# One transfer per half tile from sixteen DRAM copies, and 37 of 47 chunks in two parts

## Chip, cores and metric

The kernel runs on the eight cores of one Trainium2 chip, each on 256 of the 2048 samples, without exchange between them. The metric is the device time of the slowest core in microseconds.

## What is computed

A recommender tower: 39 embedding rows of 16 numbers per sample, three layers of products of the embeddings with the layer before, contracted with learnt weights, then sums over the 16 and three dense layers. Cut to what matters:

```python
e = stack([tbl_i[ids[:, i]] for i in range(39)], axis=1)          # B x 39 x 16
h = e
for i in range(3):
    Wr = Ws[i].reshape(39, h.shape[1], 128)
    out = relu(einsum('bfd,bgd,fgs->bsd', e, h, Wr) + bs[i])
    h, direct = (out[:, :64], out[:, 64:]) if i < 2 else (None, out)
z = concatenate(directs, axis=1).sum(-1)                          # B x 256
h = relu(concatenate([z, dense_ctx], 1) @ W_top1 + b_top1)
y = relu(h @ W_top2 + b_top2) @ W_top3
```

All of it is float32.

## The kernel before

**Tiles and chunks.** A core's 256 samples are nine tiles: seven of 32 samples, and a half tile of 16 at either end. Columns are sample x 16, so a full tile has 512 columns. Each layer's contraction runs over pairs (f, g) in chunks of up to 128 rows: 7 chunks in layer 0 (117 rows each, symmetric pairs folded), 20 in layers 1 and 2. For each chunk VectorE multiplies a tile of embeddings, x, with the layer before, h (broadcast over the chunks), and TensorE contracts the product z with the weights into PSUM: 47 chunks a tile.

**PLAN** (lines 70 to 77) cuts each layer into units of one to four chunks and gives each a kind. A "full" unit is contracted as float32. A "pool" or "own" unit is split: ScalarE rounds the product to a high part (`round_z`), the low part is product minus high part (`make_lo`, on GpSimd for "pool", on VectorE for "own"), and TensorE does three cheaper matmuls a chunk (high x weight high, high x weight low, low x weight high). "own" products lie in PSUM, in one buffer. The first chunk of layers 1 and 2 needs one matmul less. The weights are split in the same way at the start (`weight_hi` on ScalarE, `weights_lo` on VectorE). Before, 29 chunks are split: 19 "pool", 10 "own".

**Order.** VectorE runs layer 1 of tile j, layer 0 of tile j+1, layer 2 of tile j; layer 2 waits for h2, ScalarE's result of layer 1 (`finish1`). The low part of a unit is contracted three units behind its high part (`contractions`). The order on every engine is written out by hand.

**How x gets to its place.** GpSimd gathers embedding rows (ten gathers a full tile, three tiles ahead). SyncE stores them to DRAM, `x_rows`, transposed in 64-byte pieces: 39 rows of a tile, and the first 20 again behind them (the wrap), so that windows can run past the end (`store_fields`, line 422). From there SyncE loads, for each tile, the base (three transfers), the shifted windows of layer 0, `x_pairs` (six), and `x_wide` for layers 1 and 2: per chunk, partitions 0 to 63 hold one row of x and 64 to 127 another. `load_wide` (line 451) makes that with two transfers of 64 partitions each, every partition reading the same stretch of DRAM, and one more for chunk 0. `x_wide` has three buffers of half a tile. Tile 0 loads in four pieces.

SyncE's program in the steady state (lines 509 to 524), in order: wait for layer 0's products of tile j, wait for the stores of j+1, `load_base(j+1)`, `load_pairs(j+1)`; wait until layer 2 of j-1 has used its first half, `load_half(j, 1)`; wait for the end of layer 2 of j-1, `load_half(j+1, 0)`; `store_fields(j+2)`. All of it goes out on one queue.

At the start SyncE issues the ids, the loads of W0 and its mirror (line 471 on), W1 and a part of W2 (`load_weights`, lines 483 and 487, in 512-byte rows), the biases (495), the stores of tile 0, the rest of W2, and then x of tile 0. The raw weights are staged in buffers that x and z use later.

Of the kernel before, what the change touches and what calls it, by code (L numbers as in the profile page):

```python
# [58 lines left out]
WIDE_CHUNKS = PAIRED + 1  # L59

# [92 lines left out]
W2_FIRST = units(2)[W2_FIRST_UNITS[-1]][2]  # L153
# [77 lines left out]
STORES = [len(store_parts(j)) for j in range(TILES)]  # L231


def build(nc, t):
    with ExitStack() as ctx:
# [148 lines left out]

        @block.gpsimd
# [31 lines left out]
        def _(sp):  # L417
            def dram(j, row, pattern):

                return bass.AP(x_rows.tensor, X_ROWS * DIM * FIRST_ROW[j] + row * COLS[j], pattern)  # L420

            def store_fields(j):


                if j:
                    sp.wait_ge(gathered[j % AHEAD], 16 * in_slot(j, LATER_GATHERS))
                for row, g, gathers, fields in store_parts(j):
                    if j == 0:
                        for i in range(g, g + gathers):
                            sp.wait_ge(first_gathered[i], 16)  # L430
                    n = fields * TILE_ROWS[j]
                    src = rows[0:n, j % AHEAD, g * DIM:(g + gathers) * DIM].rearrange("p (f d) -> p f d", d=DIM)
                    sp.dma_start(dram(j, row, [[DIM, n], [GATHER_FIELDS[j] * COLS[j], gathers], [1, DIM]]), src  # L433
                                 ).then_inc(x_stored[j % AHEAD], 16)
# [35 lines left out]
            sp.wait_ge(pad_zero, 1)  # L470
            sp.dma_start(w_raw[0][0:PAIR_ROWS, :, :], t["W0"].rearrange("c r s -> r c s")).then_inc(w_loaded[0], 16)
            mirror = t["W0_mirror"].rearrange("c r s -> r c s")
            for g in range(1, PAIR_GROUPS):
                part = slice(g * FIELDS, (g + 1) * FIELDS)
                sp.dma_start(w0_mirror[part, 0, :], mirror[part, 0, :]).then_inc(w_loaded[0], 16)
            sp.dma_start(w0_mirror[0:PAIR_ROWS, 1:PAIR_CHUNKS, :],
                          mirror[:, 1:PAIR_CHUNKS, :]).then_inc(w_loaded[0], 16)

            def load_weights(layer, c0, c1):

                src = t[f"W{layer}"]
                if c0 == 0:
                    sp.dma_start(w_raw[layer][:, 0, :], bass.AP(src.tensor, (FIELDS - 1) * HALF * P,
                                                                [[0, 2], [P, HALF], [1, P]])).then_inc(w_loaded[layer], 16)
                    c0 = 1
                for half in range(2):
                    sp.dma_start(w_raw[layer][half * HALF:(half + 1) * HALF, c0:c1, :],  # L487
                                 bass.AP(src.tensor, (half * PAIRED + c0 - 1) * HALF * P,
                                         [[P, HALF], [HALF * P, c1 - c0], [1, P]])
                                 ).then_inc(w2_rest_loaded if c0 == W2_FIRST else w_loaded[layer], 16)  # L490

            load_weights(1, 0, WIDE_CHUNKS)
            load_weights(2, 0, W2_FIRST)
            for b, src in ((b0, t["b0"]), (b1, t["b1"]), (b2, t["b2"])):
                sp.dma_start(b[:, :], src.rearrange("(p o) -> p o", o=1)).then_inc(biases_loaded, 16)
            store_fields(0)
            load_weights(2, W2_FIRST, WIDE_CHUNKS)
# [427 lines left out]
```

## Time and profile before

| | us |
|---|---|
| median of 3 runs | 437.69 (437.14 to 439.51) |
| profiled execution | 438.32 |
| its span, slowest core (core 1) | 436.8 |
| spans of the other cores | 409.6 to 433.6 |
| TensorE busy, core 1 | 334.7 (77%) |
| VectorE busy | 281.1 (64%) |
| GpSimd busy | 259.2 (59%) |
| ScalarE busy | 181.8 (42%) |
| chain that ended last: DMA, TensorE, SyncE's queue | 39%, 31%, 14% |

The profile is of one execution, on its slowest core. Busy shares are means over a head, nine tiles and a tail; the stretch views below separate them. The mean granted TensorE clock was 0.92 on cores 0 to 3 and 0.89 on cores 4 to 7.

### The profile page before, as it was taken

To read this page: it belongs to the slowest core of one execution; us is meant where nothing else is said; L and a number is where in the kernel's file an instruction comes from. 1 tells how busy PE (TensorE), PEld (TensorE's weight loads), DVE (VectorE), ACT (ScalarE), POOL (GpSimd) and SP (SyncE) were. 2 spreads that over 40 slices of the span, in tenths; PEclk is the share of its full clock that TensorE was granted. 3 is DMA by queue.
4 is the path that set the end of the run, shared out by engine and by line. 5 is a ranking of instruction groups with operands and counts; after the bars stand their busy time and mean duration, and the time that the engine had idled before them with its cause. 6 is when DMAs were issued, how large, how long until landed. Compare 5 with 4: busy or idle time off the path is not lost.

```text
span 436.8 us, 4805 instructions; the slowest of 8 cores (409.6 to 436.8 us)
## 1 busy us (share of the span) xinstructions
PE 334.7 (77%) x1183; PEld 224.3 (51%) x1183; DVE 281.1 (64%) x301; ACT 181.8 (42%) x260; POOL 259.2 (59%) x181
## 2 busy tenths in 40 slices
PE   0004573299769935999699989949997999989997
PEld 0002463165545613565466555626665666656896
DVE  0220282376749807895879599929896899699430
ACT  0320051154426503563455358404852556374332
POOL 5871023277738914797569789917775476566330
PEclk9999557589689975999699999988999999999897
DMA  6814878997795999499969986997899489621000
GB/s 125 143 16 88 179 137 145 174 221 138 166 200 113 196 204 189 93 217 197 191 122 214 197 163 149 204 195 127 198 208 202 94 194 197 144 65 38 2 0 2
DMA packets 36088, 63.85 MB, mean 146 GB/s; under 512 B 20390, under 2 KB 29536, under 8 KB 33322
## 3 DMA queue, kind: packets, MB, share of 16 engines
q1 hardware_dynamic: 33501, 62.88, 70.3%
q0 software_dynamic: 2560, 0.66, 2.6%
q8 instruction: 11, 0.18, 0.2%
q14 instruction: 16, 0.13, 0.1%
HBM read 62.56 MB, written 0.97 MB: 145 GB/s over the span
## 4 chain that ended last, share of the span: by engine, by line
DMA 39%; PE 31%; SPq 14%; DVE 6%; issue 6%; ACT 3%; POOL 1%; DVEq 0%; ACTq 0%; POOLq 0%
DMA x_wide<-x_rows 24%; DMA x_rows<-embedding_rows 15%; PE bank L687 11%; PE bank L676 10%; PE bank L660 6%; DVE z_pool L590 3%; SPq L458 3%; SPq L487 3%; SPq L448 2%; DVE z_full L590 2%; SPq L433 2%; PE bank L710 2%; ACT z_hi_pool L783 1%; PE bank L722 1%; SPq L430 1%
## 5 line engine op out<-in xcount | busy, mean ns | idle before, releaser
L376 POOL TENSOR_TENSOR z_lo_pool<-z_pool,z_hi_pool 128x1024 fp32r<-128x1024 f32 (+2 forms) x87 | 171.4, 1980 | 87.2 <-ACT z_hi_pool L783 71.5
L783 ACT ACTIVATE z_hi_pool<-z_pool 128x1024 fp32r<-128x1024 f32 (+4 forms) x98 | 83.4, 860 | 139.0 <-DVE z_pool L590 135.6
L687 PE MATMUL bank<-z_full,w_full 128*128 128x512 f32 (+4 forms) x318 | 133.8, 557 | 0.0
L590 DVE TENSOR_TENSOR z_pool<-x_wide,bank 128x1024 f32<-128x1024 f32 (+2 forms) x90 | 84.0, 950 | 56.3 <-DMA x_wide<-x_rows 42.6
L676 PE MATMUL bank<-z_hi_pool,w_hi 128*128 128x512 f32 (+3 forms) x160 | 75.0, 473 | 40.5 <-ACT z_hi_pool L783 40.5
L391 POOL DMA_INDIRECT embedding_rows<-in_tables,table_row x80 | 76.8, 960 | 41.5 <-DVE z_lo_pool L376 25.7
L687 PEld LDWEIGHTS bank<-z_full,w_full 128*128 128x128 f32 (+2 forms) x318 | 61.5, 196 | 46.6 <-issue 41.4
L590 DVE TENSOR_TENSOR z_full<-x_wide,bank 128x1536 f32<-128x1536 f32 (+5 forms) x45 | 70.5, 1566 | 3.9 <-PE bank L687 3.9
L676 PE MATMUL bank<-z_hi_pool,w_lo 128*128 128x512 f32 (+3 forms) x160 | 62.8, 396 | 0.0
L676 PEld LDWEIGHTS bank<-z_hi_pool,w_hi 128*128 128x128 f32 (+1 forms) x160 | 32.5, 203 | 57.3 <-issue 52.6
L660 PE MATMUL bank<-z_lo_pool,w_hi 128*128 128x512 f32 (+3 forms) x160 | 58.8, 440 | 0.0
L783 ACT ACTIVATE z_hi_own<-z_own 128x1024 fp32r<-128x1024 f32 (+4 forms) x53 | 42.8, 807 | 22.8 <-DVE z_own L590 20.1
L376 DVE TENSOR_TENSOR z_lo_own<-z_own,z_hi_own 128x1024 fp32r<-128x1024 f32 (+4 forms) x44 | 44.4, 1009 | 1.3 <-ACT z_hi_own L783 1.0
L590 DVE TENSOR_TENSOR z_own<-x_wide,bank 128x1024 f32<-128x1024 f32 (+2 forms) x45 | 41.0, 911 | 5.5 <-ACT bank L790 5.5
L676 PE MATMUL bank<-z_hi_own,w_hi 128*128 128x512 f32 (+3 forms) x79 | 31.8, 406 | 12.4 <-ACT z_hi_own L783 12.3
L660 PEld LDWEIGHTS bank<-z_lo_pool,w_hi 128*128 128x128 f32 (+1 forms) x160 | 30.8, 198 | 14.3 <-issue 10.2
L676 PEld LDWEIGHTS bank<-z_hi_pool,w_lo 128*128 128x128 f32 (+1 forms) x160 | 33.1, 207 | 9.2 <-issue 4.8
L790 ACT ACTIVATE bank<-bank,b 64x512 f32<-64x512 f32 (+1 forms) x36 | 21.7, 602 | 35.2 <-PE bank L660 23.1
L740 PE MATMUL bank<-z_pool 117*128 117x256 f32 x10 | 4.6, 647 | 34.6 <-issue 34.6
L676 PE MATMUL bank<-z_hi_own,w_lo 128*128 128x512 f32 (+3 forms) x79 | 31.1, 397 | 0.0
L590 DVE TENSOR_TENSOR z_full<-x_pairs,bank 117x1536 f32<-117x1536 f32 (+2 forms) x11 | 15.4, 1407 | 22.4 <-DMA x_pairs<-x_rows 22.4
L376 POOL TENSOR_TENSOR z_hi_pool<-z_pool,z_hi_pool 64x512 fp32r<-64x512 f32 (+1 forms) x9 | 10.4, 1152 | 31.5 <-ACT z_hi_pool L783 31.5
(49 smaller groups left out, 225.0 us busy)
## 6 DMA issues: line engine op xcount, KB each, us to landing
x_wide<-x_rows SPq DMA_DIRECT2D x14, 1280.0 KB
x_wide<-x_rows SPq DMA_DIRECT2D x14, 1152.0 KB
x_pairs<-x_rows SPq DMA_DIRECT2D x21, 390.0 KB
x_pairs<-x_rows SPq DMA_DIRECT2D x21, 156.0 KB
x_wide<-x_rows SPq DMA_DIRECT2D x2, 1216.0 KB
x_wide<-x_rows SPq DMA_DIRECT2D x9, 256.0 KB, 8.6
x_wide<-x_rows SPq DMA_DIRECT2D x6, 320.0 KB, 10.9
x_base<-x_rows SPq DMA_DIRECT2D x21, 78.0 KB
```

The source lines that it names most:

```text
L376: eng.tensor_tensor(lo[r], z_of(kind, n)[r, m, cols], hi[r].bitcast(F32), ALU.subtract).then_inc(lo_made[kind], 1)
L391: pool.indirect_dma_start(out=rows[:, j % AHEAD, g * DIM:(g + 1) * DIM], out_offset=None, in_=t["tables"], in_offset=bass.IndirectOffsetOn ...
L433: sp.dma_start(dram(j, row, [[DIM, n], [GATHER_FIELDS[j] * COLS[j], gathers], [1, DIM]]), src).then_inc(x_stored[j % AHEAD], 16)
L448: sp.dma_start(chunks_of(x_pairs, j, c0, c1)[g * FIELDS:(g + 1) * FIELDS], window(j, shift(0, g), [[COLS[j], FIELDS]], c0, c1)).then_inc(d ...
L458: sp.dma_start(wide_of(j, c0, c1)[half * HALF:(half + 1) * HALF], window(j, half * PAIRED - 1, [[0, HALF]], c0, c1)).then_inc(done, 16)
L487: sp.dma_start(w_raw[layer][half * HALF:(half + 1) * HALF, c0:c1, :], bass.AP(src.tensor, (half * PAIRED + c0 - 1) * HALF * P, [[P, HALF], ...
L590: nc.vector.tensor_tensor(out, fields, by, ALU.mult).then_inc(made[kind], 1)
L660: ins = nc.tensor.matmul(acc[:, cols], w_of[r, w, :], z[r, c - c0, :], start=False, stop=(final and c == c1 - 1))
L676: nc.tensor.matmul(acc[:, cols], part[layer][r, w, :], z_hi[kind][r, n % HI_RING[kind], c - c0, cols], start=(c == 0 and part is w_hi), st ...
L687: ins = nc.tensor.matmul(acc[:, cols], w_of, z_full[r, n % FULL_RING, c - c0, cols], start=(c == 0), stop=(final and c == c1 - 1))
L783: nc.scalar.activation(z_hi[kind][r, n % HI_RING[kind], m, 0:COLS[j]], z_of(kind, n)[r, m, 0:COLS[j]], ACT.Copy).then_inc(hi_made[kind], 1)
L790: nc.scalar.activation(out, acc[part, cols], ACT.Relu, bias=bias[part, :]).then_inc(done, 1)
```

## The change

The weights' layout is made on the host: each of W0, its mirror, W1 and W2 comes as one contiguous row per partition. Their loads and the biases' move from SyncE to ScalarE's queue, at the head of its program; ScalarE also issues the two wrap stores of tile 0, behind the rounding of W0. The split of W2's load into a first part and a rest is gone.

For every later tile the wrap is no longer stored from SBUF but copied in DRAM, and sixteen copies of the tile's wide rows are made in DRAM (`copy_rows`): eight with the low half's rows, eight with the high half's. `load_half` is then one transfer of 128 partitions, of which each eight read one copy. The copies stand on SyncE ahead of the wait for layer 0's products, and `load_pairs` waits for them. Tile 0 is loaded as before.

The plan splits 37 chunks instead of 29: 22 "pool" in 12 units (19 in 11 before), 15 "own" in 10 units (10 in 6), and 10 "full" (18). Units a tile: 26 (23).

```diff
@@ PLAN
-    ((1, "own"), (2, "pool"), (2, "pool"), (2, "own"), (3, "full"), (2, "pool"), (1, "pool"), (2, "own"),
-     (4, "full"), (1, "pool")),
-    ((1, "pool"), (2, "pool"), (1, "full"), (2, "pool"), (1, "own"), (3, "full"), (2, "pool"), (2, "own"),
-     (4, "full"), (2, "pool")),
+    ((1, "own"), (2, "pool"), (2, "own"), (2, "pool"), (1, "own"), (2, "pool"),
+     (2, "own"), (2, "pool"), (3, "full"), (2, "pool"), (1, "own")),
+    ((1, "pool"), (2, "own"), (1, "full"), (2, "pool"), (2, "own"), (2, "pool"),
+     (1, "own"), (2, "pool"), (3, "full"), (2, "pool"), (1, "own"), (1, "pool")),
@@ sync
+            def copy_rows(j):
+
+                def copies(first, n, c0, chunks):
+                    return bass.AP(x_copies.tensor, (j * COPIES + first) * WIDE_CHUNKS * TILE + c0 * COLS[j],
+                                   [[WIDE_CHUNKS * TILE, n], [1, chunks * COLS[j]]])
+
+                sp.dma_start(dram(j, FIELDS, [[1, WRAP * COLS[j]]]),
+                             dram(j, 0, [[1, WRAP * COLS[j]]])).then_inc(x_copied, 16)
+                for half in range(2):
+                    sp.dma_start(copies(half * COPIES // 2, COPIES // 2, 1, PAIRED),
+                                 dram(j, half * PAIRED, [[0, COPIES // 2], [1, PAIRED * COLS[j]]])
+                                 ).then_inc(x_copied, 16)
+                sp.dma_start(copies(0, COPIES, 0, 1),
+                             dram(j, FIELDS - 1, [[0, COPIES], [1, COLS[j]]])).then_inc(x_copied, 16)
...
             def load_half(j, half):
                 c0, c1 = half * HALF_CHUNKS, WIDE_CHUNKS if half or j == LAST else HALF_CHUNKS
-                load_wide(j, c0, c1, wide_loaded[wide_place(j, c0) % WIDE_RING])
+                src = bass.AP(x_copies.tensor, j * COPIES * WIDE_CHUNKS * TILE + c0 * COLS[j],
+                              [[WIDE_CHUNKS * TILE, COPIES], [0, P // COPIES], [1, (c1 - c0) * COLS[j]]])
+                sp.dma_start(wide_of(j, c0, c1), src).then_inc(wide_loaded[wide_place(j, c0) % WIDE_RING], 16)
...
             for j in range(LAST):
+                wait_stored(j + 1)
+                copy_rows(j + 1)
                 wait_z_made(sp, j, 0)
-                wait_stored(j + 1)
                 load_base(j + 1)
+                sp.wait_ge(x_copied, 16 * COPIES_A_TILE * (j + 1))
                 load_pairs(j + 1)
@@ scalar
+            act.wait_ge(pad_zero, 1)
+            act.dma_start(w_raw[0][0:PAIR_ROWS, :, :], t["W0"].rearrange("r (c s) -> r c s", s=P)).then_inc(w_loaded[0], 16)
+            mirror = t["W0_mirror"].rearrange("r (c s) -> r c s", s=P)
+            act.dma_start(w0_mirror[FIELDS:PAIR_ROWS, 0, :], mirror[FIELDS:PAIR_ROWS, 0, :]).then_inc(w_loaded[0], 16)
+            act.dma_start(w0_mirror[0:PAIR_ROWS, 1:PAIR_CHUNKS, :], mirror[:, 1:PAIR_CHUNKS, :]).then_inc(w_loaded[0], 16)
+            for l in (1, 2):
+                act.dma_start(w_raw[l][:, :, :], t[f"W{l}"].rearrange("r (c s) -> r c s", s=P)).then_inc(w_loaded[l], 16)
+            for b, src in ((b0, t["b0"]), (b1, t["b1"]), (b2, t["b2"])):
+                act.dma_start(b[:, :], src.rearrange("(p o) -> p o", o=1)).then_inc(biases_loaded, 16)
             act.wait_ge(w0_added, 1)
             for u, _, _ in units(0):
                 weight_hi(0, u)
+            for part in wrap_parts(0):
+                wait_first_gathers(act, part)
+                store_part(act, 0, part).then_inc(x_stored[0], 16)
```

## Rows read from the trace of the kernel before

**Rows 1.** Page, part 2: busy tenths of the DMA engines in 40 slices.

```profile
DMA  6814878997795999499969986997899489621000
```

**Rows 2.** Chain of waits, core 1: start us, us, what.

```profile
230.94 18.95 DMA x_wide<-x_rows
...
269.37 22.92 DMA x_wide<-x_rows
```

**Rows 3.** Windows, core 1: columns as in the first row.

```profile
core 1: us, PE busy (x) PEld busy (x) DVE busy (x) ACT busy (x) POOL busy (x), PEclk, DMA share, GB/s
187.60:231.00 43.40, 38.51 (x123) 24.36 (x122) 33.66 (x33) 20.72 (x26) 32.27 (x22) 0.92 0.90 179
231.00:269.40 38.40, 35.99 (x122) 22.53 (x121) 33.60 (x32) 20.67 (x26) 32.83 (x22) 1.00 0.90 183
269.40:313.60 44.20, 37.82 (x122) 23.89 (x121) 33.61 (x33) 20.68 (x26) 29.71 (x19) 0.92 0.89 176
368.00:378.00 10.00, 10.00 (x36) 6.42 (x35) 9.92 (x11) 4.80 (x7) 5.92 (x4) 1.00 1.01 210
390.50:391.50 1.00, 1.00 (x4) 0.47 (x3) 1.00 (x2) 0.92 (x1) 0.36 (x1) 1.00 1.04 393
264.00:275.00 11.00, 11.00 (x38) 6.61 (x37) 11.00 (x11) 7.25 (x9) 10.40 (x8) 1.00 0.85 176
```

**Rows 4.** Waits, core 1: engine, line, releaser: us in total, times, longest.

```profile
DVE z_pool L590 <- ACT bank L790: 13.7, 6, 4.2
...
SPq L466 <- DMA x_rows<-embedding_rows: 25.6, 8, 6.9
```

**Rows 5.** Timeline, VectorE, core 1: start us, us, engine line op.

```profile
45.62 0.69 DVE L590 TENSOR_TENSOR z_full<-x_pairs,bank 117x512 f32<-117x512 f32 x1 [19.46 <-DMA x_pairs<-x_rows]
...
56.30 0.43 DVE L590 TENSOR_TENSOR z_own<-x_wide,bank 128x256 f32<-128x256 f32 x1 [5.46 <-ACT bank L790]
...
194.85 0.68 DVE L590 TENSOR_TENSOR z_own<-x_wide,bank 128x512 f32<-128x512 f32 x1
195.44 1.21 DVE L590 TENSOR_TENSOR z_pool<-x_wide,bank 128x1024 f32<-128x1024 f32 x1
...
396.54 0.41 DVE L590 TENSOR_TENSOR z_own<-x_wide,bank 128x256 f32<-128x256 f32 x1
```

**Rows 6.** Timeline, core 1: a gather on GpSimd, then SyncE's issues.

```profile
9.64 0.94 POOL L391 DMA_INDIRECT embedding_rows<-in_tables,table_row  x1 [0.27 <-issue]
...
18.34 2.48 SPq L495 DMA_DIRECT2D b<-in_b  x3
22.82 13.93 SPq L433 DMA_DIRECT2D x_rows<-embedding_rows  x4
...
41.13 0.30 SPq L442 DMA_DIRECT2D x_base<-x_rows  x3
```

**Rows 7.** Timeline, SyncE's issues: core 0 (first row), core 4 (the others).

```profile
20.41 12.92 SPq L433 DMA_DIRECT2D x_rows<-embedding_rows  x4
...
18.81 2.18 SPq L433 DMA_DIRECT2D x_rows<-embedding_rows  x4
...
25.20 1.15 SPq L442 DMA_DIRECT2D x_base<-x_rows  x3
```

**Rows 8.** Chain of waits, core 1: TensorE on whole (L687) and split chunks.

```profile
340.23 3.43 PE bank L687 x8
...
345.51 1.82 PE bank L676 x8
```

**Rows 9.** Timeline, GpSimd, core 6: a gather and a low part.

```profile
213.92 0.96 POOL L391 DMA_INDIRECT embedding_rows<-in_tables,table_row  x1 [0.16 <-issue]
214.90 2.39 POOL L376 TENSOR_TENSOR z_lo_pool<-z_pool,z_hi_pool 128x1024 fp32r<-128x1024 f32 x1
```

**Rows 10.** Windows, core 6, columns as in rows 3.

```profile
150.00:200.00 50.00, 50.00 (x142) 31.11 (x141) 41.97 (x39) 24.17 (x30) 38.62 (x27) 0.80 0.84 167
217.00:253.00 36.00, 36.00 (x123) 22.70 (x122) 33.87 (x33) 20.95 (x26) 32.94 (x23) 1.00 0.89 188
```

More of the change, by code:

```diff
@@ L59 @@
 WIDE_CHUNKS = PAIRED + 1
+COPIES = 16
 HALF_CHUNKS = WIDE_CHUNKS // 2
@@ L207, in wide_loads_up_to @@
 def wide_loads_up_to(n):
-    return sum(2 + i % 2 for i in range(1, n + 1) if i % WIDE_RING == n % WIDE_RING)
+    return sum(1 for i in range(1, n + 1) if i % WIDE_RING == n % WIDE_RING)
 def lo_on_vector(j, layer, u):
@@ L219, in store_parts, with wrap_parts @@
     n = GATHER_FIELDS[j]
-    parts = [(0, 0, FIELDS // n, n), (FIELDS // n * n, FIELDS // n, 1, FIELDS % n),
-             (FIELDS, 0, WRAP // n, n), (FIELDS + WRAP // n * n, WRAP // n, 1, WRAP % n)]
-    return sorted((part for part in parts if part[3]), key=lambda part: part[1] + part[2])
+    parts = [(0, 0, FIELDS // n, n), (FIELDS // n * n, FIELDS // n, 1, FIELDS % n)]
+    return [part for part in parts if part[3]]
+def wrap_parts(j):
+    n = GATHER_FIELDS[j]
+    parts = [(FIELDS, 0, WRAP // n, n), (FIELDS + WRAP // n * n, WRAP // n, 1, WRAP % n)]
+    return [part for part in parts if part[3]]
 def in_slot(j, counts):
@@ L230 @@
 LATER_GATHERS = [0] + GATHERS[1:]
-STORES = [len(store_parts(j)) for j in range(TILES)]
+STORES = [len(store_parts(j)) + (0 if j else len(wrap_parts(j))) for j in range(TILES)]
+COPIES_A_TILE = 4
 def build(nc, t):
@@ L309, in build @@
         biases_loaded = sem("biases_loaded")
+        x_copied = sem("x_copied")
         base_loaded = sem("x_base_loaded")
@@ L383, in wait_weights, with dram, wait_first_gathers, store_part @@
                 eng.wait_ge(w_lo_made[l], len(split_units(l)))
+        def dram(j, row, pattern):
+            return bass.AP(x_rows.tensor, X_ROWS * DIM * FIRST_ROW[j] + row * COLS[j], pattern)
+        def wait_first_gathers(eng, part):
+            _, g, gathers, _ = part
+            for i in range(g, g + gathers):
+                eng.wait_ge(first_gathered[i], 16)
+        def store_part(eng, j, part):
+            row, g, gathers, fields = part
+            n = fields * TILE_ROWS[j]
+            src = rows[0:n, j % AHEAD, g * DIM:(g + gathers) * DIM].rearrange("p (f d) -> p f d", d=DIM)
+            return eng.dma_start(dram(j, row, [[DIM, n], [GATHER_FIELDS[j] * COLS[j], gathers], [1, DIM]]), src)
         @block.gpsimd
@@ L417, in _ @@
         def _(sp):
-            def dram(j, row, pattern):
-                return bass.AP(x_rows.tensor, X_ROWS * DIM * FIRST_ROW[j] + row * COLS[j], pattern)
             def store_fields(j):
@@ L426, in store_fields @@
                     sp.wait_ge(gathered[j % AHEAD], 16 * in_slot(j, LATER_GATHERS))
-                for row, g, gathers, fields in store_parts(j):
+                for part in store_parts(j):
                     if j == 0:
[L429 to L434, printed above, removed]
+                        wait_first_gathers(sp, part)
+                    store_part(sp, j, part).then_inc(x_stored[j % AHEAD], 16)
+            def copy_rows(j):
[10 more added lines that the diff above has]
+                             dram(j, FIELDS - 1, [[0, COPIES], [1, COLS[j]]])).then_inc(x_copied, 16)
             def window(j, row, lead, c0, c1):
@@ L468, in _ @@
             sp.dma_start(ids_and_starts[:, :, :], t["ids_and_starts"]).then_inc(ids_loaded, 16)
[L470 to L495, printed above, removed]
             store_fields(0)
-            load_weights(2, W2_FIRST, WIDE_CHUNKS)
             wait_stored(0)
@@ L890, with by_partition, wide_weights @@
     W0 = given["L0_rec_W0"]
+    def by_partition(chunks):
+        return np.ascontiguousarray(chunks.transpose(1, 0, 2)).reshape(chunks.shape[1], -1)
+    def wide_weights(W):
+        W = W.reshape(FIELDS, HALF, P)
+        c = np.arange(1, WIDE_CHUNKS)
+        low, high = (np.concatenate([W[FIELDS - 1:], W[half * PAIRED + c - 1]]) for half in range(2))
+        return by_partition(np.concatenate([low, high], axis=1))
     tables = [given[f"tbl_{i}"] for i in range(FIELDS)]
@@ L895 @@
         "tables": np.concatenate(tables, axis=0),
-        "W0": W0[(f * FIELDS + partner).ravel()].reshape(shape),
-        "W0_mirror": W0[(partner * FIELDS + f).ravel()].reshape(shape),
-        "W1": given["L0_rec_W1"], "W2": given["L0_rec_W2"],
+        "W0": by_partition(W0[(f * FIELDS + partner).ravel()].reshape(shape)),
+        "W0_mirror": by_partition(W0[(partner * FIELDS + f).ravel()].reshape(shape)),
+        "W1": wide_weights(given["L0_rec_W1"]), "W2": wide_weights(given["L0_rec_W2"]),
         "b0": given["L0_rec_b0"], "b1": given["L0_rec_b1"], "b2": given["L0_rec_b2"],
```

10 lines of the change are left out of this document (4 added, 6 removed).

## Prediction

> **What bounds the kernel now.** I read the page's slices first [rows 1]: from the fourth slice to the thirty-fifth the DMA engines are busy for mostly 0.7 to 0.9 of the time, with dips that recur tile by tile. The chain of waits [rows 2] says where: once per tile it ends on a transfer x_wide<-x_rows of 19 to 23 us (five in all, two stand there, 38.4 us apart). The windows over three such periods, 43.4, 38.4 and 44.2 us long [rows 3], give what each engine needs for a full tile: VectorE 33.6 us, GpSimd 29.7 to 32.8, ScalarE 20.7, TensorE 36.0 where it hardly waits. Each is under the mean period of 42.0, and the queue is at 0.89 to 0.90: the transfers set it.
>
> Why the transfers take so long: while only x_wide loads run, the queue stays at 210 GB/s with its engines full; the weights of the top layers, 128 partitions in one transfer and each row from its own place, ran at 393 GB/s; base and pairs of a tile at 176 [rows 3]. A tile moves 117 x 7 chunks of 2 KB and a base of 117 x 2 KB, together 1.92 MB, in 10.9 us; its x_wide is 128 x 40 KB = 5.24 MB, in 25.0 us. SyncE waits for stored rows 25.6 us in 8 waits, 3.2 us each [rows 4]. The sum is 39.1 us; the 2.9 us up to 42.0 are issue and waits for VectorE. SyncE puts them one behind the other: pairs(j+1), second half(j), first half(j+1), stores, wait. Each x_wide load of before is two transfers of 64 partitions whose rows all read one 20 KB stretch. [...]
>
> Ahead of that lies a head. On core 1, the slowest, the first product comes at 45.62 us and layer 1 of tile 0 at 56.30 [rows 5]. SyncE issues weights and biases until 20.8, then takes 13.93 us for four stores and loads the base at 41.13 [rows 6]; core 4 takes 2.18 us for the same stores and loads the base at 25.20 [rows 7]. Core 0, of core 1's die, takes 12.92 for them.
>
> **The change, part by part.** *Weights.* Twelve loads become five, which with three biases leave SyncE for ScalarE's queue, and W1 and W2 come in rows of 10 KB instead of 512 bytes: some 3.4 MB, at 210 to 393 GB/s 9 to 16 us, landed by 11 to 18 us. SyncE then waits only for the gathers. GpSimd issues the fifth, the last of tile 0, by 10.6 [rows 6]; if it lands like a store, 3.2 later, the last stores go out at about 13 and the base follows as late behind the first store as on core 4 (25.20 - 18.81 = 6.4 [rows 7]), so at 19 to 20. Two of the four stores are now ScalarE's, behind w0_added and the three high parts of W0; if W0 came late, x_stored and all that follows would slip with it. Core 1's first product follows its base by 4.5 us, so it comes at 23 to 24, and layer 1 10.7 us behind it as now: 34 [rows 5, 6]. Bounds: 30 at the earliest; 46 if the slow steps of core 1's die stay (base, pairs and x_wide are then slow instead of the stores).
>
> *x_wide loads.* Five transfers a tile become two of 128 partitions, with 16 sources instead of one. The trace has no such load. Bounds: 210 GB/s (nothing gained, 25.0 us) and 393 (13.3). I take 340, 15.4 us: the shape is that of the 393, but that held for 1 us, and the sibling cores load too. A gain of 9.6 us a tile.
>
> *Copies.* Four DRAM-to-DRAM transfers a tile: two of 8 x 38 KB, one of 16 x 2 KB, the wrapped rows of 40 KB (in place of a store of 40 KB in 64-byte pieces); 0.69 MB. They are queued on SyncE behind wait_stored and ahead of wait_z_made, load_base and load_pairs; pairs waits for their landing, and behind it both halves. Nothing in the trace writes long rows to DRAM. Bounds: 1.8 us at 393 GB/s with no landing, and 3.9 at 176 plus the longest wait for stores, 6.9 [rows 4], 11 us. I take 3.4 (at 210) + 3.2 (a mean store) = 6.6. Cover: they are issued after the first half lands, some 13 us into a tile, while VectorE works on layers 1 and 0, which ends about 23 us in; without that cover they cost their 6.6. [...]
>
> The transfer cycle becomes 10.9 + 15.4 + 3.2 + 6.6 + 2.9 = 39.0 us.
>
> *The new split.* Eight chunks go from whole to split. TensorE: a whole chunk is two matmuls of 0.43 us (3.43 for 8), a split one three of 0.228 (1.82 for 8) [rows 8], so 0.857 against 0.68: 8 x 0.17 = 1.4 less, 34.6 us. VectorE: five more own chunks need their low part, 0.53 us each, and seven more instructions cost some 0.07 of overhead (0.68 us for 512 elements, 1.21 for 1024) [rows 5]: 33.6 + 2.7 + 0.5 = 36.8. GpSimd: two more low parts of two chunks and one less of one, with 2.39 us and some half of it: +3.6, so 36.4, and ten gathers that each leave a gap of 0.16 [rows 9], 38.0 in tiles that gather. ScalarE: 20.7 + 8 x 0.53 and overhead, 25.5: beside the rest. VectorE also waits for ScalarE's h1 or h2, 13.7 us in 6 waits [rows 4], 2.3 each, once a tile, and the cover of that wait, layer 0's products, stays: 36.8 + 2.3 = 39.1. So compute needs 39.1 and transfers 39.0. Where only TensorE bound the old split (its 36.0 of 36.0 in one period of core 6 [rows 10], against 18 x 0.857 + 29 x 0.68 = 35.1), the period was 0.9 over the demand; I add as much: **40 us a full tile**. What is late next is VectorE and GpSimd, not TensorE.
>
> **The sum**, on core 1 (span 436.8, execution 438.3, 1.5 around it; median 437.7). Start-up: layer 1 of tile 0 at 34. The transfers run in line from base(0) at 19: 20 us until the first x_wide(0) and stores(1) are in, as now; then copies 7, pairs 10, two halves 16, stores 3, and for tile 2 copies 7, pairs 11, half 8, stores 3, copies(3) 7, pairs 11, half 8: it is the second half of tile 2 at about 132 that layer 1 of that tile waits for, 7 us behind VectorE. The rest of tile 2 then takes 33, so layer 1 of tile 3 starts at 165 (now 194.85 [rows 5]). Four tiles of 40: 325. Tile 7 with the short layer 0 of tile 8: 36.5, 361.5. What follows layer 1 of the last tile is 40.2 now (436.8 - 396.54), and stays. 361.5 + 40.2 + 1.5 = 403; less the 0.6 by which the profiled execution is over the median, and rounded for the copies that may hide at the start: **401 us**.
>
> **Rivals.**
> 1. *The x_wide loads don't get faster* (the limit is what the cores get from DRAM, not the shape). Against it: another load of the same core reached 393 [rows 3]. The cycle is then 10.9 + 25.0 + 3.2 + 6.6 + 2.9 = 48.6; four halves at 4.8 more put tile 3 at 184; 184 + 194 + 37 + 40.2 + 1.5 = 457, slower than before. It turns slower above 47 us a tile, that is, under some 220 GB/s. Chance 0.06.
> 2. *The copies take 11 us* and hold up pairs: cycle 43.4, and 4.4 more three times at the start: 178 + 173 + 36.5 + 40.2 + 1.5 = 429. For it: eight rows a transfer, DRAM at both ends. Chance 0.14.
> 3. *TensorE's clock.* Core 6 had a granted clock of 0.80 for 50 us, with TensorE full [rows 10]; there 142 matmuls took 50 us against 123 in 36. With 34.6 / 0.80 = 43.3 TensorE binds at 43 us a tile: 401 + 4 x 3 + 3 = 416. For it: less waiting means denser matmuls. Against it: the busy share hardly grows (34.6 of 40 against 36 of 42). Chance 0.12.
> 4. *The head stays slow* on one die: 34 becomes 46, 413. Chance 0.06.
> 5. *Better:* 393 GB/s and copies of 5 us leave a transfer cycle of 35.3, compute alone binds (39.1), and tiles 1 and 2 lose 14 us of stall: 401 - 4 - 14 = 383. Chance 0.17.
>
> **How the numbers follow.** The forecast, 401 (its own range 390 to 412), has 0.45. The range 382 to 427 takes in rivals 3 to 5 and most of 2. A measurement of this kernel tells 0.5% (2.2 us) from no change: slower by more is rival 1, 0.06; within it, the edge between rivals 1 and 2, 0.02; faster 0.92.
>
> **What would show it.** Head: first product of every core at 22 to 26 us, SyncE's base at about 19. Loads: a stretch with x_wide alone at over 300 GB/s, and 7.5 to 8 us a half. Copies: from issue to SyncE's next instruction behind their wait. Split: VectorE 36.8 busy a tile, GpSimd 36.4, TensorE 34.6. Cycle: starts of layer 1 about 40 us apart, with the chain of waits no longer resting on x_wide but on products, low parts and h2. I am wrong if x_wide stays near 210 GB/s, if pairs wait for the copies in every tile, or if the tiles run at VectorE's bare 36.8.

## The result, and the profile after

The changed kernel takes 467.35 us (median of 4 runs, 465.42 to 469.41) beside 437.41 for the kernel before, measured with it (434.8 to 439.51): ratio 1.0688, interval 1.0614 to 1.0762. (Executions come in a fast and a slow state; ratios here compare fast runs alone, medians take all.) It is slower, where 401 was forecast. The profiled execution took 467.19 us, its span is 464.5.

The page of the changed kernel: its span, the DMA slices with their rates, and the chain; the slices answer to [rows 1]:

```profile
span 464.5 us, 5358 instructions; the slowest of 8 cores (444.4 to 464.5 us)
...
DMA  7667699669669967997699839994999389411000
GB/s 214 127 168 138 161 197 215 116 149 186 130 158 198 215 121 162 182 212 137 140 184 210 159 105 192 207 188 107 170 209 196 80 198 204 92 50 47 0 1 0
...
DMA 48%; PE 18%; DVE 9%; issue 7%; SPq 7%; ACT 6%; POOL 3%; DVEq 0%; ACTq 0%; POOLq 0%
```

The DMA engines are busy in most slices, as before, and no slice is over 215 GB/s: the faster loads are not there. The chain, 39% DMA before, is 48% DMA now. Its pieces on core 7, the slowest (start us, us, what), show the same transfer as in [rows 2], no shorter, and a new one, the copies:

```profile
128.91 4.44 DMA x_copies<-x_rows
136.12 24.79 DMA x_wide<-x_copies
...
183.79 23.93 DMA x_wide<-x_copies
```

Each of these x_wide pieces runs from the issue of one half tile's load to its landing; the pairs queued ahead of it take the first 9 to 11 us, its own 2.62 MB the rest. The windows over two periods of core 7, and over a stretch in which only x_wide loads run, beside [rows 3]:

```profile
core 7: us, PE busy (x) PEld busy (x) DVE busy (x) ACT busy (x) POOL busy (x), PEclk, DMA share, GB/s
194.30:241.10 46.80, 38.80 (x131) 26.02 (x130) 37.83 (x40) 24.58 (x30) 36.03 (x23) 0.93 0.84 169
241.10:289.40 48.30, 37.25 (x131) 24.86 (x129) 37.84 (x40) 24.59 (x30) 36.03 (x23) 0.93 0.80 166
...
148.00:160.00 12.00, 4.63 (x17) 3.42 (x15) 0.69 (x1) 0.00 (x0) 5.36 (x4) 0.78 1.01 215
```

215 GB/s with all engines full, against 210 in [rows 3]: a tile's 5.24 MB take 24 to 25 us, as before. The period is 46.8 to 48.3 where no engine is busy for more than 38.8. The waits of core 7 (engine, line, releaser: us, times, longest) answer to [rows 4]:

```profile
DVE z_own L598 <- DMA x_wide<-x_copies: 27.4, 5, 9.9
DVE z_lo_own L384 <- ACT z_hi_own L791: 25.2, 51, 1.5
...
SPq L446 <- DMA embedding_rows<-in_tables,table_row: 87.3, 5, 20.1
SPq L499 <- DMA x_rows<-embedding_rows: 55.3, 9, 12.2
...
SPq L520 <- DMA x_copies<-x_rows: 21.0, 8, 3.4
```

VectorE waits for x_wide, and 51 times, new in this number, for ScalarE's high part of an "own" product. SyncE waits 6.1 us a time for stored rows (3.2 before), as the wait now stands right behind the stores, and 2.6 us in each of eight tiles for the copies (L520). Its longest wait, for the gathers that the stores need (L446), falls while the x_wide halves still load. One tile of SyncE's queue on core 7 (timeline: start us, us, issue):

```profile
172.96 0.51 SPq L458 DMA_DIRECT2D x_rows<-x_rows  x1
173.51 1.32 SPq L461 DMA_DIRECT2D x_copies<-x_rows  x2
...
179.46 3.33 SPq L479 DMA_DIRECT2D x_pairs<-x_rows  x6
183.79 9.21 SPq L496 DMA_DIRECT2D x_wide<-x_copies  x2
210.93 2.92 SPq L408 DMA_DIRECT2D x_rows<-embedding_rows  x2
220.16 0.51 SPq L458 DMA_DIRECT2D x_rows<-x_rows  x1
```

From the copies to pairs 6.5 us, to x_wide 4.3, to the stores 27.1 (x_wide loads all through it), to the next copies 9.2: 47.2 in all, everything in line.

The head did most of what was forecast (VectorE's timeline, answering to [rows 5]; first two rows core 7, last two core 1):

```profile
25.59 0.69 DVE L598 TENSOR_TENSOR z_full<-x_pairs,bank 117x512 f32<-117x512 f32 x1 [4.07 <-DMA x_pairs<-x_rows]
...
35.82 0.43 DVE L598 TENSOR_TENSOR z_own<-x_wide,bank 128x256 f32<-128x256 f32 x1 [5.72 <-ACT direct L798]
```

```profile
25.34 0.69 DVE L598 TENSOR_TENSOR z_full<-x_pairs,bank 117x512 f32<-117x512 f32 x1 [2.95 <-DMA x_pairs<-x_rows]
...
42.79 0.43 DVE L598 TENSOR_TENSOR z_own<-x_wide,bank 128x256 f32<-128x256 f32 x1 [7.62 <-ACT direct L798]
```

Core 1's first product comes 20 us earlier than in [rows 5]. But from there layer 1 of tile 3 is reached on core 7 only at 194.3 us, on core 1 at 194.9, as late as before: the transfers have eaten the gain.

### The profile page after: what moved, and what is told of

Same layout as the page of the kernel before. It is cut to its first block, busy times and chain, and to the rows that moved or that the text cites. A ratio compares the mean times of both kernels' runs of the same rounds, so it can differ in the third digit from the quotient of the medians.

```text
span 464.5 us, 5358 instructions; the slowest of 8 cores (444.4 to 464.5 us)
## 1 busy us (share of the span) xinstructions
PE 341.4 (74%) x1255; PEld 237.3 (51%) x1255; DVE 315.6 (68%) x369; ACT 213.6 (46%) x308; POOL 287.3 (62%) x190
## 2 busy tenths in 40 slices
DMA packets 24290, 68.78 MB, mean 148 GB/s; under 512 B 15381, under 2 KB 17790, under 8 KB 21138
## 4 chain that ended last, share of the span: by engine, by line
DMA 48%; PE 18%; DVE 9%; issue 7%; SPq 7%; ACT 6%; POOL 3%; DVEq 0%; ACTq 0%; POOLq 0%
DMA x_wide<-x_copies 21%; DMA x_rows<-embedding_rows 18%; PE bank L684 6%; DVE z_own L598 5%; DMA x_copies<-x_rows 4%; PE bank L695 4%; PE bank L668 4%; DMA embedding_rows<-in_tables,table_row 4%; ACT z_hi_own L791 3%; SPq L479 3%; DVE z_pool L598 3%; PE bank L718 2%; POOL z_lo_pool L384 2%; ACT bank L798 2%; SPq L489 2%
## 5 line engine op out<-in xcount | busy, mean ns | idle before, releaser
L384 POOL TENSOR_TENSOR z_lo_pool<-z_pool,z_hi_pool 128x1024 fp32r<-128x1024 f32 (+4 forms) x96 | 199.3, 2083 | 104.5 <-ACT z_hi_pool L791 102.8
L791 ACT ACTIVATE z_hi_pool<-z_pool 128x1024 fp32r<-128x1024 f32 (+2 forms) x107 | 96.2, 900 | 89.4 <-DVE z_pool L598 83.4
L791 ACT ACTIVATE z_hi_own<-z_own 128x512 fp32r<-128x512 f32 (+2 forms) x89 | 65.7, 739 | 98.6 <-DVE z_own L598 95.4
L384 DVE TENSOR_TENSOR z_lo_own<-z_own,z_hi_own 128x512 fp32r<-128x512 f32 (+3 forms) x80 | 71.8, 897 | 39.6 <-ACT z_hi_own L791 25.2
L684 PE MATMUL bank<-z_hi_pool,w_hi 128*128 128x512 f32 (+1 forms) x187 | 77.0, 415 | 29.2 <-ACT z_hi_pool L791 29.0
L598 DVE TENSOR_TENSOR z_own<-x_wide,bank 128x512 f32<-128x512 f32 (+2 forms) x81 | 68.3, 843 | 36.4 <-DMA x_wide<-x_copies 27.4
L695 PE MATMUL bank<-z_full,w_full 128*128 128x512 f32 (+5 forms) x174 | 79.2, 589 | 0.4 <-DVE z_full L598 0.4
L668 PE MATMUL bank<-z_lo_pool,w_hi 128*128 128x512 f32 (+1 forms) x187 | 66.3, 441 | 11.3 <-POOL z_lo_pool L384 11.2
L684 PE MATMUL bank<-z_hi_pool,w_lo 128*128 128x512 f32 (+1 forms) x187 | 73.0, 394 | 0.0
L684 PEld LDWEIGHTS bank<-z_hi_pool,w_hi 128*128 128x128 f32 x187 | 38.8, 207 | 49.3 <-issue 43.0
L668 PE MATMUL bank<-z_lo_own,w_hi 128*128 128x512 f32 (+3 forms) x124 | 39.5, 376 | 0.2 <-DVE z_lo_own L384 0.2
```

The lines of the kernel that those rows point to most:

```text
L384: eng.tensor_tensor(lo[r], z_of(kind, n)[r, m, cols], hi[r].bitcast(F32), ALU.subtract).then_inc(lo_made[kind], 1)
L598: nc.vector.tensor_tensor(out, fields, by, ALU.mult).then_inc(made[kind], 1)
L668: ins = nc.tensor.matmul(acc[:, cols], w_of[r, w, :], z[r, c - c0, :], start=False, stop=(final and c == c1 - 1))
L684: nc.tensor.matmul(acc[:, cols], part[layer][r, w, :], z_hi[kind][r, n % HI_RING[kind], c - c0, cols], start=(c == 0 and part is w_hi), st ...
L695: ins = nc.tensor.matmul(acc[:, cols], w_of, z_full[r, n % FULL_RING, c - c0, cols], start=(c == 0), stop=(final and c == c1 - 1))
L791: nc.scalar.activation(z_hi[kind][r, n % HI_RING[kind], m, 0:COLS[j]], z_of(kind, n)[r, m, 0:COLS[j]], ACT.Copy).then_inc(hi_made[kind], 1)
```

## Experiments

Theory from this trace: x_wide loads run no faster than before, for a reason to be found, and the copies are time added to a queue that is the bound. Rivals: the copies hide and the new split is the cost; or something in the head.

**1. Shorter rows (two kernels).** The 393 GB/s of [rows 3] were rows of 2 KB, x_wide's are of 20 KB. The loads of the changed kernel, and those of the kernel before, were written as ten pieces of 2 KB a partition:

```diff
-                              [[WIDE_CHUNKS * TILE, COPIES], [0, P // COPIES], [1, (c1 - c0) * COLS[j]]])
+                              [[WIDE_CHUNKS * TILE, COPIES], [0, P // COPIES], [COLS[j], c1 - c0], [1, COLS[j]]])
```

> The changed kernel, with each x_wide load written as pieces of one chunk (2 KB a piece, same bytes, same 16 copies, still one transfer of 128 partitions a half tile) instead of one piece of 18 to 20 KB a partition. Theory L (the length of a piece sets the rate: 13 GB/s an engine at 10 to 20 KB in the changed kernel, 22 to 24 at 1 to 2 KB): x_wide alone runs at over 300 GB/s, the 25 us of loads a tile become 15 to 17, and with the period of tiles 3 to 6 falling from 47 to 40 to 42 and two tiles of start-up some 5 us shorter each, the time is 420 to 435 us. Theory D (the rate is what DRAM or the copies' place gives to all cores at once): x_wide stays at 205 to 215 GB/s and the time within 465 to 471.

> The kernel before, with its x_wide loads of 64 partitions cut into pieces of one chunk (2 KB) and nothing else: same single source, same five transfers a tile. Theory L alone: the queue runs at over 300 GB/s with x_wide alone and the time falls to 405 to 420 us (tiles at 36 to 37 us instead of 42). [...]

466.64 us (ratio 1.0660, 1.0612 to 1.0708), and 436.61 beside 438.26. The pages show the same packet counts as without the edit, 24290 and 36088: the pieces were joined again, so nothing follows for the length of a row from these two. Experiment 5 answers it.

**2. One part at a time.** The changed kernel with the split of before; the kernel before with the new split; the kernel before with the change's weights, queue and tile-0 stores only:

```diff
-    ((1, "own"), (2, "pool"), (2, "own"), (2, "pool"), (1, "own"), (2, "pool"),
-     (2, "own"), (2, "pool"), (3, "full"), (2, "pool"), (1, "own")),
+    ((1, "own"), (2, "pool"), (2, "pool"), (2, "own"), (3, "full"), (2, "pool"), (1, "pool"), (2, "own"),
+     (4, "full"), (1, "pool")),
...
```

> The changed kernel with the plan of before (29 split chunks), everything else as changed. If transfers alone set the period (copies added, loads no faster), tiles 3 to 6 stay at 45 to 47 us and only the last tiles gain their 4 us each: 455 to 462 us. If the split of 37 costs in every tile (VectorE waits 25 us for the high parts of own units in the changed kernel), the period falls to 41 to 43 and the time to 435 to 448.

> The kernel before with the new plan (37 split chunks), nothing else. If the transfers hide the split's cost in tiles 1 to 6, only tiles 7 and 8 lose 4 us each: 441 to 448 us. If it costs in every tile, 2 to 4 us each: 450 to 470.

> The kernel before with the weights' new layout and their loads on ScalarE's queue, the two wrap stores of tile 0 there too; loads of x_wide, wraps and plan as before. If the head is the gain it looks (first product at 23 to 27 us in the changed kernel against 30 to 46 before) and tiles run as before: 418 to 428 us. If the start is then bound by the transfers of x of tiles 0 to 2, which begin earlier but are as long, still 420 to 430; if ScalarE's queue holds up h of tile 0: 430 to 438.

459.15 us (ratio 1.0450, 1.0403 to 1.0497); 449.37 beside 438.26, between its two forecasts; 418.08 (ratio 0.9717, 0.9671 to 0.9764). The kernel before, measured again with each group of kernels, had medians of 432.7 to 438.3, so what is compared between groups is good to some 5 us. The head alone gains 12 (by the ratio) to 15 (by the medians); copies and single loads on top of it cost 32 to 41; the split costs some 8 more there and 11 in the kernel before. On core 7 of the kernel before with the new split, the periods from layer 1 of tile 3 on were 43.6, 42.3, 43.6 and 41.0 us, and VectorE waited in them for no load: a new bound, taken up in experiment 7.

**3. Copies without their readers.** The changed kernel with the split of before, the copies made and waited for, and x_wide loaded from x_rows as before:

```diff
             def load_half(j, half):
...
-                sp.dma_start(wide_of(j, c0, c1), src).then_inc(wide_loaded[wide_place(j, c0) % WIDE_RING], 16)
+                load_wide(j, c0, c1, wide_loaded[wide_place(j, c0) % WIDE_RING])
```

> The changed kernel with the split of before (29 chunks) and the loads of x_wide as before, from x_rows in five transfers a tile; the sixteen DRAM copies are made and waited for as in the change, but nobody reads them. Theory (the copies cost their time on SyncE's queue in every tile, and the loads from them gain nothing): the same as with the loads from the copies, 459 us, within 5. Rival (the single transfers from the copies are themselves slower than the loads of before, and the copies are hidden): 418 to 430.

463.84 us (ratio 1.0686, 1.0622 to 1.0750), within 5 of the 459.15 with the readers (by the ratios some 10 above it). Against the kernel of experiment 4, measured with it and without copies (419.69), the copies with the waits around them cost 44 us, over eight tiles 5.5 a tile. Whether reading from them gives a little back isn't settled at this accuracy; experiment 4 shows that it would not be by the rate.

**4. The loads without the copies.** The head-only kernel with the change's form of load, 16 sources for 8 partitions each, from rows of x_rows that are there anyway (the copies are left out, so layers 1 and 2 multiply other rows of x than they should; only the time is used):

```diff
+                src = dram(j, half, [[COLS[j], COPIES], [0, P // COPIES], [1, (c1 - c0) * COLS[j]]])
+                sp.dma_start(wide_of(j, c0, c1), src).then_inc(wide_loaded[wide_place(j, c0) % WIDE_RING], 16)
```

> The kernel of before with the change's weights and head (418 us), and x_wide loaded as in the change, one transfer a half from 16 sources for 8 partitions each; but these sources are rows of x_rows that are stored anyway, so no copies are made, and layers 1 and 2 multiply the wrong rows of x. Theory (16 by 8 loads run at 210 GB/s like the loads of before): 418 us, within 5, and 25 us of transfers a tile as before. Rival (they are faster when no copies precede them, 15 us a tile): 395 to 405.

419.69 us (ratio 0.9691, 0.9640 to 0.9741): the head's 418, no more. A window with x_wide alone on its slowest core:

```profile
core 5: us, PE busy (x) PEld busy (x) DVE busy (x) ACT busy (x) POOL busy (x), PEclk, DMA share, GB/s
219.00:234.00 15.00, 9.79 (x34) 6.36 (x33) 8.00 (x8) 4.95 (x6) 8.12 (x6) 0.92 1.00 213
```

So the form itself is slow, with or without copies beside it.

**5. What makes a load slow.** Behind the output, one load of 2.62 MB at a time into one half-tile buffer, first over places and sources, then over the order alone:

```diff
+            def probe(*transfers):
+                nonlocal done
+                for dst, src in transfers:
+                    sp.dma_start(dst, bass.AP(tables, 0, src + [[1, n]])).then_inc(probed, 16)
+                    done += 16
+                sp.wait_ge(probed, done)
...
+                probe((whole, [[2 * n, 2], [0, 64]]))
+                probe((whole, [[2 * n, 4], [0, 32]]))
+                probe((whole, [[2 * n, 8], [0, 16]]))
+                probe((whole, [[2 * n, 16], [0, 8]]))
+                probe((whole, [[0, 16], [2 * n, 8]]))
+                probe((whole, [[2 * n, 32], [0, 4]]))
+                probe((whole, [[2 * n, 64], [0, 2]]))
+                probe((whole, [[0, 2], [2 * n, 64]]))
+                probe((whole, [[2 * n, P]]))
+                probe((whole, [[0, P]]))
```

> The kernel before with loads of half a tile (2.62 MB into x_wide) added behind its output, one at a time, twice over: (1) one source of x_rows, two transfers of 64 partitions, as before; (2) sixteen sources of 20 KB, 40 KB apart, eight partitions each, from a DRAM tensor of the kernel's own, as the change; (3) 128 separate rows 40 KB apart from that tensor; (4) the sixteen sources and (5) the 128 rows 40 KB apart in the embedding tables, an input; (6) these 128 rows as two transfers of 64 partitions; (7) one source for 128 partitions in the tables; (8) sixteen sources 520 KB apart; (9) 128 rows end to end. The sum of time is not compared. Theory P (partitions reached): (1) and (6) 12 us and more, all 128-partition loads 8. Theory R (a stretch that many partitions read is slow, whatever its place): (3), (5), (6), (9) take 7 to 8 us, the others 12 to 13. Theory M (the kernel's own DRAM tensors are slow, inputs fast): (1), (2), (3) 12 to 13, the rest 7 to 8. Theory L (rows of 20 KB are slow): all 12 to 13.

> The kernel of before with 22 loads of 2.62 MB into one half-tile buffer of x_wide behind the output, one at a time, from the input tables, 20 KB a partition; only the order in which the 128 partitions take their sources differs: two transfers of 64 partitions from one source each; one transfer with 2, 4, 8, 16, 32, 64 or 128 sources in turn, each for so many neighbouring partitions; two that repeat 8 or 64 sources over the partitions; one source for all. The span is not to be compared with other kernels. Theory (the way in which one transfer is cut over the 16 DMA engines decides, by the outermost count of the source, as neighbouring partitions that are written at the same time get in each other's way): 16 sources by 8, and the one that repeats 8 sources over 16 groups of 8, both 12.5 to 13.2 us; 128 sources and one source 7 to 8.5 us; two transfers of 64 partitions 12.5 to 13; 32 by 4 and 64 by 2 as the 128, 7 to 9. Rival (how many partitions read the same place in DRAM decides): 32 by 4 and 64 by 2 fall in steps from 13 to 8, the 8 sources repeated over 16 groups are as fast as the 128, and 2, 4 and 8 sources are slower still than 13.

From the first of the two (core 1, first of two rounds, time from first to last packet): 16 sources by 8 partitions 12.6 us from a tensor that the kernel writes and 12.9 from the input, 128 separate rows 8.3 and 8.2, one source for all 128 partitions 7.2, and the 128 separate rows in two transfers of 64 partitions 13.0. None of the four theories holds as it was put: neither the place in DRAM nor the shared source nor the 20 KB row is the cause, and 128 partitions in one transfer aren't enough. The second, in windows inside each load on core 1, in the order of the diff (columns as above; DMA share and GB/s are the last two):

```profile
core 1: us, PE busy (x) PEld busy (x) DVE busy (x) ACT busy (x) POOL busy (x), PEclk, DMA share, GB/s
438.00:480.00 42.00, 0.00 (x0) 0.00 (x0) 0.00 (x0) 0.00 (x0) 0.00 (x0) 0.50 0.13 54
490.00:530.00 40.00, 0.00 (x0) 0.00 (x0) 0.00 (x0) 0.00 (x0) 0.00 (x0) 0.50 0.25 59
538.00:558.00 20.00, 0.00 (x0) 0.00 (x0) 0.00 (x0) 0.00 (x0) 0.00 (x0) 0.50 0.50 106
564.00:574.00 10.00, 0.00 (x0) 0.00 (x0) 0.00 (x0) 0.00 (x0) 0.00 (x0) 0.50 1.02 217
579.00:589.00 10.00, 0.00 (x0) 0.00 (x0) 0.00 (x0) 0.00 (x0) 0.00 (x0) 0.50 0.98 213
593.00:599.00 6.00, 0.00 (x0) 0.00 (x0) 0.00 (x0) 0.00 (x0) 0.00 (x0) 0.50 1.01 362
604.00:609.00 5.00, 0.00 (x0) 0.00 (x0) 0.00 (x0) 0.00 (x0) 0.00 (x0) 0.50 0.91 369
615.00:660.00 45.00, 0.00 (x0) 0.00 (x0) 0.00 (x0) 0.00 (x0) 0.00 (x0) 0.50 0.13 54
664.50:670.50 6.00, 0.00 (x0) 0.00 (x0) 0.00 (x0) 0.00 (x0) 0.00 (x0) 0.50 0.99 386
674.00:680.00 6.00, 0.00 (x0) 0.00 (x0) 0.00 (x0) 0.00 (x0) 0.00 (x0) 0.50 0.79 335
```

The outermost count of the source decides. With 2, 4 and 8 the DMA share is 0.13, 0.25 and 0.50, that is 2, 4 and 8 of 16 engines, whether the outer step repeats one source (2 by 64, eighth row) or not. With 16 all engines work, at 213 to 217 GB/s, even where each group of 8 partitions reads eight different rows (fifth row); with 32, 64 and 128 they work at 335 to 386. The same 128 partitions and the same bytes: at 16 an engine takes 1.5 us for a packet of 20 KB, at 32 it takes 0.9. Worked out in the same way, from shares and rates, the slow packets begin at 4: with 2 sources two engines move 54 GB/s, 0.8 us a packet, and with 4 sources four engines move hardly more, 59 GB/s, 1.4 us a packet. The rival, that readers of one place disturb each other, falls with the fifth, eighth and tenth rows.

No run shows why a packet is slow with 4, 8 and 16 sources (1.4 to 1.5 us, worked out as above) and fast with 2, 32, 64 and 128 (0.8 to 0.9): the traces don't say which partitions an engine writes. That neighbouring partitions written at the same time get in each other's way, the reason that the expectation gave, stays the author's guess.

**6. Two ways around the copies.** In the head-only kernel, one load of 128 partitions with two sources straight from x_rows; and the two transfers of before on two queues at once, the high half (partitions 64 to 127) issued by ScalarE:

```diff
+                    sp.dma_start(wide_of(j, c0, c1),
+                                 window(j, -1, [[PAIRED * COLS[j], 2], [0, HALF]], c0, c1)).then_inc(done, 16)
```

```diff
+                    if units(2)[u][1] >= HALF_CHUNKS > units(2)[u - 1][1] and 1 <= j < LAST - 1:
+                        wait_first_half_used(act, j)
+                        load_high(j + 1, 1)
+                if j + 2 <= LAST:
+                    act.wait_ge(x_stored[(j + 2) % AHEAD], 16 * in_slot(j + 2, STORES))
+                    wait_z_made(act, j, 2)
+                    load_high(j + 2, 0)
```

> The kernel of before with the change's weights and head (418 us), where the two transfers of 64 partitions of each x_wide load become one of 128 partitions with two sources, straight from x_rows, no copies. Theory (the cut over the engines by the outermost count decides): an outermost count of 2 is either cut within the 64, and each engine then has 8 neighbouring partitions as with the 16 copies, 210 GB/s and 415 to 422 us; or it is cut in two, and two engines carry it all, far slower, over 800 us. Rival (128 partitions in one transfer reach twice the rate of 64, whatever the source): 340 GB/s, 395 to 405 us.

> The kernel of before with the change's weights and head (418 us), where the high-half transfer of each x_wide load (partitions 64 to 127, from tile 2 on) is issued by ScalarE on its own queue, so that it runs beside the low-half transfer of SyncE; no copies. Theory (each half alone is held at 205 GB/s by its 64 partitions, and both together are not): a half tile lands in 8 to 10 us instead of 13, the transfer cycle falls from 42 to 34 to 37, and compute (36 to 37 a tile) sets the period: 385 to 400. Rival (the queues share the engines' turn and the rate of both stays at 210 GB/s): 415 to 425.

The first took 943.90 us (ratio 2.1742, 2.1648 to 2.1836), mostly at 54 to 56 GB/s and a DMA tenth of 1 in its slices: two engines, as in experiment 5 (0.13 at 54). The second took 419.73 (ratio 0.9642, 0.9587 to 0.9698), nothing beside 418; on its core 3, with both queues loading:

```profile
core 3: us, PE busy (x) PEld busy (x) DVE busy (x) ACT busy (x) POOL busy (x), PEclk, DMA share, GB/s
219.00:234.00 15.00, 9.65 (x34) 6.09 (x34) 7.69 (x7) 4.54 (x6) 7.98 (x6) 0.95 1.00 222
```

My forecast for it, 385 to 400 because the halves would add, fell: two transfers do not make up for one.

**7. The change with one number changed.** Thirty-two copies, each for four partitions, so that the outermost count is 32; with the new split, and with the split of before:

```diff
-COPIES = 16
+COPIES = 32
```

> The changed kernel with one number changed: thirty-two DRAM copies, each read by four partitions, in place of sixteen, each read by eight (1.4 MB of copies a tile instead of 0.69). Theory (the outermost count of the source decides the rate of a load): x_wide loads at 300 to 340 GB/s, 8 to 9 us a half instead of 13; copies use 16 DMA engines and take 4 to 6 us as before; the transfer cycle falls to about 39, and the split of 37 chunks with its 41 to 43.5 us a tile sets the period: 467 - 3 x 15 to - 7 x 7.5 = 415 to 422. Rival (inside the kernel the loads stay at about 210 GB/s, beside the other cores' transfers): 465 to 480, the additional bytes added.

> The changed kernel with thirty-two copies and the split of before (29 chunks). Theory (transfers need about 39 us a tile, compute 36 to 37): a period of 39 to 40 and 8 us under the version with 37 chunks split, 400 to 412, faster than the version with the change's head alone (418). Rival (compute and transfers wait for each other in turn, and the copies stay in the way of pairs in every tile): 418 to 430, no better than the head alone.

435.96 us (11 runs; ratio 0.9978, 0.9925 to 1.0031), where 415 to 422 was expected, and 405.24 (402.96 to 406.67; ratio 0.9305, 0.9255 to 0.9356), inside its 400 to 412. The first number is 31 us under the changed kernel for one constant, though it makes twice the copies: the count is the cause inside the kernel too. That the copies themselves got faster, their own count rising from 8 to 16, is no rival: with the split of before, SyncE takes 9.3 to 10.9 us from the copies of a tile to its pairs (three tiles of core 7), against 6.8 to 8.6 with sixteen copies. The second is the fastest kernel of this study. Windows on core 7, first with the new split: four periods, then x_wide alone.

```profile
core 7: us, PE busy (x) PEld busy (x) DVE busy (x) ACT busy (x) POOL busy (x), PEclk, DMA share, GB/s
184.30:229.50 45.20, 39.00 (x130) 25.47 (x129) 37.73 (x39) 24.59 (x30) 36.02 (x23) 0.92 0.67 194
229.50:271.80 42.30, 36.36 (x130) 23.44 (x130) 37.88 (x39) 24.59 (x30) 36.13 (x23) 1.00 0.67 207
271.80:315.40 43.60, 37.73 (x131) 24.75 (x130) 37.83 (x40) 24.60 (x30) 33.43 (x19) 0.96 0.65 196
315.40:356.40 41.00, 36.72 (x130) 23.31 (x129) 37.63 (x40) 24.71 (x30) 27.76 (x14) 1.00 0.52 173
...
265.00:269.00 4.00, 4.00 (x17) 2.94 (x16) 3.73 (x4) 1.14 (x3) 3.83 (x3) 1.00 0.92 381
```

Then with the split of before: two periods, then x_wide alone.

```profile
172.40:209.50 37.10, 36.07 (x123) 22.61 (x122) 33.71 (x33) 20.77 (x26) 32.40 (x21) 1.00 0.85 226
209.50:247.20 37.70, 35.97 (x123) 22.50 (x122) 33.68 (x32) 20.67 (x26) 32.79 (x22) 1.00 0.83 231
...
214.00:224.00 10.00, 8.27 (x30) 5.11 (x29) 6.46 (x7) 3.83 (x6) 6.75 (x5) 1.00 0.99 406
```

x_wide now runs at 381 and 406 GB/s, beside the other cores' transfers. With the split of before the period is 37 to 38 us and TensorE is busy for 36 of it. With the new split it is 41.0 to 45.2 while the transfers' share has fallen to 0.52 to 0.67: compute sets it, and no engine alone. VectorE is busy for 37.6 to 37.9 and idle for the rest. TensorE's busy time has not fallen (36.4 to 36.7 at full clock), and the period goes with its granted clock: 41.0 and 42.3 us at 1.00, 43.6 at 0.96, 45.2 at 0.92. Over three periods (229.5 to 356.4) VectorE's waits are

```profile
DVE z_lo_own L384 <- ACT z_hi_own L791: 8.1, 18, 0.8
DVE z_lo_own L384 <- PE bank L668: 3.2, 2, 2.4
```

2.7 us a tile for ScalarE's high part of an "own" unit, which has one product buffer (product, high part, low part, one after the other), and 1.1 for TensorE to free a low part. That the one product buffer is to blame is read from these waits; no run gave "own" units a second one.

## Why the prediction was wrong

By its own steps, on core 7: layer 1 of tile 3 at 194.3 instead of 165; four tiles of 46.8, 48.3, 47.0 and 48.1, 190.2 instead of 160; tile 7 40.1 instead of 36.5; the rest 39.9 (464.5 - 424.6) instead of 40.2. Together 464.5, 62.8 over the 401.7 of its four terms. The start went wrong by the same loads as the tiles: the second half of tile 2, forecast for about 132, landed at 160.9 (136.12 + 24.79), and from there to layer 1 of tile 3 it took 33.4, as forecast (33).

*x_wide loads: the step that failed.* "I take 340, 15.4 us: the shape is that of the 393." It measured 215 GB/s, 24 to 25 us a tile, the lower bound of that step. The shape was not that of the 393: those loads have a separate source for each of 128 partitions, the change's have sixteen for eight partitions each, and experiment 5 shows these at 386 and 217. Rival 1 had the price nearly right (cycle 48.6 and 457 us; measured 46.8 to 48.3 and 467) and too small a chance, 0.06, because its condition was put as a limit of the core's DRAM, which another load of [rows 3] refuted, and not as one of the transfer's shape, which nothing refuted. With the count changed, and nothing else, the kernel loses 31 of the 66 us between forecast and result.

*The new split: the second step.* "40 us a full tile", out of 36.8 of VectorE and 2.3 of waiting, was 41.0 to 45.2 where compute alone set it. VectorE was busy for 37.8 instead of 36.8, and stood some 4 us instead of 2.3; the forecast had only the old wait for h1 and h2 in it, which nearly went (0.3 us in three periods), and none for the high parts of the added "own" units. GpSimd (36.0 for 36.4) and ScalarE (24.6 for 25.5) came as forecast; TensorE's 34.6 did not: 36.4 to 36.7 at full clock. No run shows why TensorE's busy time did not fall. With the loads mended, the split of before is 31 us faster than the new one (405.24 against 435.96), over the start and the seven full tiles; with the slow loads it hid behind them down to 8.

*Copies: right in size, and not hidden.* 6.6 were forecast, 6.4 to 7.2 measured from the copies to pairs (three tiles of core 7), 5.5 a tile by experiment 3 for all that the copies bring with them. That pairs wait for them in every tile was one of the forecast's signs of being wrong, and it came; its sum had them uncovered, though, so this moved the time little. Eight rows a transfer, rival 2's reason, did leave engines idle: in the trace of core 7 the 38-KB packets of the copies run eight at a time, the second transfer's behind the first's (the DMA share is 0.44 from 129.5 to 132.5), as with the 8 sources of experiment 5. The 11 us of that rival did not come, though: the packets ran mostly at 19 to 27 GB/s each, and the sixteen of a tile took 3.5 to 4.6 us. What was not costed is the wait for stores that now stands ahead of the copies, 6.1 us a time instead of 3.2; by the 5.5 a tile not all of it shows.

*Head: right for the first product, half for layer 1.* First products came at 22.7 to 27.3 us on the eight cores (22 to 26 forecast), SyncE's base at 18.2 to 19.8 (19). Layer 1 of tile 0 came at 34.2 to 35.8 on cores 4 to 7 and at 41.3 to 43.2 on the others, as in rival 4, where six pairs loads took core 1's queue 8.01 us against 2.75 on core 7. It did not set the end, since tile 1 waited for transfers. Alone this part is worth 12 to 15 us.

*Clock.* Rival 3 did not come as put, a stretch at 0.80 in which TensorE binds: the periods of core 7 have 0.93, those with mended loads 0.92 to 1.00. With the new split and mended loads, though, the period went with the clock, by 2.9 us between 1.00 and 0.92 at the same work; no run changes the clock alone.

The 405 us of the last kernel lie near 401, but for another reason than the forecast's: it has fast loads, as forecast, and the old split.

## What to carry to other kernels

Before a bandwidth is taken over from another transfer, compare the whole pattern on both sides, the outermost count of the source above all: here counts of 2, 4 and 8 left engines idle (DMA share 0.13, 0.25 and 0.50), and 16 by 8 ran at 217 GB/s where 32 by 4 ran at 362. A change that adds a cost in order to make a transfer faster should be tried by that transfer alone first, as in experiment 5. Work that was moved here from TensorE to three other engines in turn cost their waits for each other, not only their busy time (2.7 us a tile for ScalarE's high parts alone), and this was hidden in part while transfers set the period (the new split cost 8 us with the slow loads, 31 with the mended ones).

## What the runs showed of the hardware

- One source read by all 128 partitions loads as fast as 128 separate rows: 7.2 to 7.6 us for 2.62 MB, against 7.5 to 8.6.
- Two transfers of 64 partitions on two queues at once moved 222 GB/s together; on one queue, one behind the other, it is 210.
- The odd one of two neighbouring cores is mostly the slower: in 14 of 16 pairs over the four runs of the changed kernel (460.8 to 464.5 against 444.4 to 447.3 in the profiled one), in 15 of 16 of the fastest kernel, in 47 of 52 of the kernel before measured with it. The cause was not looked for.
